# Up products of routed expert tiles from split factors, with the high halves stored over dead tensors

## The edit

The up columns are split like the gate columns, and the up products take three passes from halves. The high halves of 2048 columns for each of 8 experts need twice the room: `whi_main` (1536 columns each: gate and the first half of up) takes the place of the first shared block and what lies beside it, and `whi_last` (512 columns each) lies over the first two buffers of the hidden halves and over `X`, whose chunks are in DRAM by then (`x_stored`). The splits are cut in pieces and ordered anew over steps 16 to 31, with one piece on GpSimd. The attention's tiles are placed anew in the on-chip memory, so the load of the second token tile waits for the last use of the hidden values, the clears of `v1` move from ahead of the tiles to between the sends of tiles 20, 21, 34 and 35, and ScalarE no longer waits for all sends before one step of the attention. The plain copy of the turned tokens (`xT`) is gone.

```diff
+        main, last = (0, GATE_UP), (GATE_UP, 4 * HID)          # GATE_UP = 3 * HID = 1536
+        HI_MID = {29: [(3, 512, 1024)], 30: [(0, 1024, GATE_UP)], 31: [(2, *last)]}
+        HI_END = {16: [(4, *main)], 17: [(5, *main)], 18: [(4, *last)], 19: [(5, *last)], 20: [(3, *last)], 25: [(6, *main)],
+                  26: [(7, *main)], 27: [(6, *last), (7, *last)], 28: [(2, *main), (3, 0, 512)],
+                  29: [(3, 1024, GATE_UP), (0, 0, 1024)], 30: [(1, *main)], 31: [(0, *last), (1, *last)]}
+        LO = {16: [(4, *main)], 17: [(5, *main)], 18: [(4, *last)], 19: [(5, *last)], 20: [(3, *last)], 25: [(6, *main)],
+              26: [(7, *main)], 27: [(6, *last), (7, *last)], 28: [(2, *main)], 29: [(3, *main)], 30: [(0, *main)],
+              31: [(2, *last), (0, *last), (1, *last)]}
-        SPLIT = {16: 3, 17: 4, 18: 5, 25: 6, 26: 7, 28: 2, 29: 0, 30: 1}
...
+            store(2)
             sp.dma_start(W[:, 0, :], w_dram[NSH0]).then_inc(w_loaded[0], 16)
             sp.dma_start(W[:, 1, 0:LATE_COLS], w_dram[NSH0 + 1, :, 0:LATE_COLS]).then_inc(w_loaded[1], 16)
-            store(2)
...
+            pool.wait_ge(whi_ready, nth_hi[(1, GATE_UP)])
+            main_cols = W[:, 1, 0:GATE_UP]
+            pool.tensor_tensor(main_cols.bitcast(F32R), main_cols, hi_cols(1, *main).bitcast(F32), ALU.subtract
+                               ).then_inc(added, 1)
...
+            def split_hi(e, first, end):
                 act.wait_ge(w_loaded[e], 16)
-                if e < 3:
+                if end <= GATE_UP and e < 4:
                     act.wait_ge(h_used, LAST_FIRST_BLOCK)
-                elif e == 3:
+                elif end <= GATE_UP:
                     act.wait_ge(logits_ready, 1)
-                act.copy(W_hi[:, e], W[:, e, 0:KT * HID]).then_inc(whi_ready, 1)
+                elif e < 2:
+                    act.wait_ge(h_used, NU - 1)
+                else:
+                    act.wait_ge(x_stored[e // 2 - 1], 16)
+                    if e == 2:
+                        act.wait_ge(hlo_ready, NU - 1)
+                act.copy(hi_cols(e, first, end), W[:, e, first:end]).then_inc(whi_ready, 1)
...
             def ups(i, p, e):
                 wait(pe, hid_ready, i - 1)
                 for k in range(KT):
-                    at = (KT + k) * HID
-                    last = pe.matmul(up[p][:], xT[p][:, k], W[:, ds(e, 1), at:at + HID], start=(k == 0), stop=(k == KT - 1))
+                    cols = slice((KT + k) * HID, (KT + k + 1) * HID)
+                    whi = W_hi[0][:, ds(e, 1), KT * HID:GATE_UP] if k == 0 else W_hi[1][:, ds(e, 1), :]
+                    pe.matmul(up[p][:], xT_hi[p][:, k], whi, start=(k == 0), stop=False)
+                    pe.matmul(up[p][:], xT_hi[p][:, k], W[:, ds(e, 1), cols].bitcast(F32R), start=False, stop=False)
+                    last = pe.matmul(up[p][:], xT_lo[p][:, k], whi, start=False, stop=(k == KT - 1))
                 last.then_inc(up_ready, 1)
...
-                dve.tensor_copy(xT[p][:].rearrange("p k t -> p (k t)"), x_turned[:, 0:D])
...
+                if i == 1:
+                    sp.wait_ge(h_used, NSH0 * HT * NCH)
                 sp.dma_start(x[p][:], xg_dram[ds(i * 128, 128), :]).then_inc(x_loaded[p], 16)
...
+                if i in (20, 34):
+                    pool.memset(v1[i == 34][:], 0.0)
+                    pool.drain()
+                elif i in (21, 35):
+                    last = pool.memset(v1[i == 35][:, :, :, DH1:DH1 + 1], 1.0)
...
-            for p in range(2):
-                act.wait_ge(y_stored[p], 16 * ((NT + 1 - p) // 2))
             keep((1, "k", 0))
```

More of the change, by code:

```diff
@@ L40 @@
 LATE_COLS = WN - HID
-BELOW_MIDDLE = 8456
+GATE_UP = 3 * HID
+BELOW_ROWS, BELOW_HALVES = 12336, 2208
 LAST_FIRST_BLOCK = NSH0 * HT * NCH - HT
@@ L512, in _, with attention_tiles @@
             finish(PAIRS - 1)
-def attention_tiles(nc):
-    t = {}
+def attention_tiles(nc, t):
     with ExitStack() as ctx:
@@ L523, in attention_tiles @@
         with ExitStack() as place:
[L524 to L527, removed]
+            for p in range(2):
+                sb(f"v1{p}", [128, CH, NH1, 32], F32, place)
+        sb("cb0", [128, HT, 512])
+        sb("cb1", [128, HT, 512])
+        sb("prT2", [128, 4, 128])
         for n, shape in (("bq4", [128, KT]), ("bkm", [128, 2, KT]), ("bvt", [128, D]), ("nmx0", [128, 4, 4]), ("nmx1", [128, 4, 4]),
@@ L566, in attention_tiles @@
                              ("keyT1", [128, KT, CH, 128]), ("keyT0", [128, KT, CH, 128]),
-                             ("v10", [128, CH, NH1, 32]), ("v11", [128, CH, NH1, 32]), ("pen0", [128, CH, 128]),
+                             ("XNT", [128, KT, T]), ("pen0", [128, CH, 128]),
                              ("pen1", [128, CH, 128]), ("w", [128, 3, KT, D]), ("bv", [128, D]), ("bqk", [128, 2, KT])):
@@ L578, in attention_tiles @@
         sb("xn", [128, CH, D])
-        sb("cb0", [128, HT, 512])
-        sb("cb1", [128, HT, 512])
+        sb("hi", [128, KT, T], F32R)
         for n in ("hid0", "hid1"):
@@ L1533, in top1, with shared_feed_forward @@
     dve.drain()
-def shared_feed_forward(nc, block, sems, X, XN, plain, W, W_hi, x_halves, w_dram, under_tokens, raw1, raw1_loaded, shared, rw, eb, h, hstd, cst, home, slots_blank,
+def shared_feed_forward(nc, block, sems, X, XN, plain, middle, W, W_hi, x_halves, w_dram, under_tokens, raw1, raw1_loaded, shared, rw, eb, h, hstd, cst, home, slots_blank,
                         xg_dram, sums, x_stored, slots, slot_weight, tile_expert, tanh_col):
@@ L1551, in shared_feed_forward @@
         two = lambda f, n, *a: [f(f"{n}{p}", *a) for p in range(2)]
-        hhi, hlo = two(sb, "hhi", [128, 512], F32R), two(sb, "hlo", [128, 512], F32R)
+        hhi, hlo = ([middle[n], sb(f"{name}1", [128, 512], F32R)] for n, name in enumerate(("hhi", "hlo")))
         hid1 = sb("hid1", [128, 512])[:]
         hid_of = lambda u: hid1 if u % 2 else plain[u >= NU - U]
-        SPLIT = {16: 3, 17: 4, 18: 5, 25: 6, 26: 7, 28: 2, 29: 0, 30: 1}
-        nth_split = {e: n + 1 for n, e in enumerate(SPLIT.values())}
+        main, last = (0, GATE_UP), (GATE_UP, 4 * HID)
[6 more added lines that the diff above has]
+              31: [(2, *last), (0, *last), (1, *last)]}
+        in_order = [piece for u in range(NU) for table in (HI_MID, HI_END) for piece in table.get(u, [])]
+        nth_hi = {(e, end): n + 1 for n, (e, first, end) in enumerate(in_order)}
+        hi_cols = lambda e, first, end: W_hi[0][:, e, first:end] if end <= GATE_UP else W_hi[1][:, e, first - GATE_UP:end - GATE_UP]
         hrstd = sb("hrstd", [128, B])
@@ L1792, in block1_hi @@
                 act.copy(shared[1][0][:, cols], raw1[:, cols]).then_inc(block_hi, 1)
-            def split_hi(u):
-                e = SPLIT[u]
+            def split_hi(e, first, end):
                 act.wait_ge(w_loaded[e], 16)
-                if e < 3:
+                if end <= GATE_UP and e < 4:
                     act.wait_ge(h_used, LAST_FIRST_BLOCK)
-                elif e == 3:
+                elif end <= GATE_UP:
                     act.wait_ge(logits_ready, 1)
-                act.copy(W_hi[:, e], W[:, e, 0:KT * HID]).then_inc(whi_ready, 1)
+                elif e < 2:
[5 more added lines that the diff above has]
+                act.copy(hi_cols(e, first, end), W[:, e, first:end]).then_inc(whi_ready, 1)
             unscale(LATE[0])
@@ L1812, in _ @@
             for u in range(NU):
+                if u == NU - U:
+                    act.wait_ge(x_stored[0], 16)
                 silu(u)
+                for piece in HI_MID.get(u, []):
+                    split_hi(*piece)
                 keep_hhi(u)
-                if u in SPLIT:
-                    split_hi(u)
+                for piece in HI_END.get(u, []):
+                    split_hi(*piece)
                 if u == 0:
@@ L1987, in add_half, with split_lo @@
                 last.then_inc(y_free, 1)
[L1989 to L1993, removed]
+            def split_lo(e, first, end):
+                dve.wait_ge(whi_ready, nth_hi[(e, end)])
+                cols = W[:, e, first:end]
+                dve.tensor_tensor(cols.bitcast(F32R), cols, hi_cols(e, first, end).bitcast(F32), ALU.subtract
+                                  ).then_inc(wlo_ready, 1)
             dve.reciprocal(hrstd[:], hstd[:])
@@ L2049, in _ @@
                     experts_of_tiles()
-                elif u in SPLIT:
-                    split_lo(u)
+                for piece in LO.get(u, []):
+                    split_lo(*piece)
         def add_last(dve):
@@ L2059, in add_last, with routed_tiles @@
             last.then_inc(y_free, 2)
-        return add_last, late_loaded, wlo_ready, choice_done, h_used, y_free
-def routed_tiles(nc, block, sems, X, W, W_hi, xg_dram, sum_dram, sums, sums_blank, x_stored, tile_expert, cst, y_stored, later, before):
-    add_last, late_loaded, wlo_ready, choice_done, h_used, y_free = before
```

(40 more changed lines are left out.)

## The program it belongs to

```python
def _ffn(x, w1, w2, w3):
    return jax.nn.silu(x @ w1.T) * (x @ w3.T) @ w2.T      # w1: gate, w3: up, w2: down; 256 -> 512 -> 256

shared = sum(_ffn(xf, sw1[i], sw2[i], sw3[i]) for i in range(2))
logits = xf @ router_w.T + expert_bias                     # 8 experts
rw, sel = jax.lax.top_k(logits, 2)
combine = jnp.einsum('tk,tke->te', softmax(rw), one_hot(sel, 8))
for e in range(8):
    out = out + combine[:, e, None] * _ffn(xf, w1[e], w2[e], w3[e])
x = x + tanh(g_ffn[0]) * (out + shared)
```

## Baseline

| | |
|---|---|
| time, median of 3 runs | 874.73 us (873.8 to 875.25) |
| profiled execution: time, span | 878.76 us, 877.0 us |
| PE (TensorE matmul) busy | 777.4 us, 89% |
| DVE (VectorE) busy | 507.2 us, 58% |
| ACT (ScalarE) busy | 392.5 us, 45% |
| POOL (GpSimd) busy | 227.8 us, 26% |
| the 40 slices: PE | 4466389998999999999999888996788999999997 |
| the 40 slices: granted TensorE clock | 9878789999999999999999999999899999999999 |

### One profiled run, no edit

The page is one execution under the profiler, slowest core; times in us unless marked ns, Lnnn a source line. Parts: engine busy times, 40 slices in busy tenths (PEclk is TensorE's granted clock), DMA queues, the critical chain, the costliest instruction groups (busy, mean ns, idle before and its releaser), DMA issues.

```text
span 877.0 us, 14799 instructions
## 1 busy us (share of the span) xinstructions
PE 777.4 (89%) x5188; PEld 604.4 (69%) x5188; DVE 507.2 (58%) x1186; ACT 392.5 (45%) x806; POOL 227.8 (26%) x208
## 2 busy tenths in 40 slices
PE   4466389998999999999999888996788999999997
PEld 3355277787886777777777545655567878888886
DVE  5477865465354333333333488879766665765644
ACT  4468555243243222222222478778655434243222
POOL 0179110026602222222222328575310000000000
PEclk9878789999999999999999999999899999999999
DMA  8357651015251333333322510201004005050040
GB/s 302 125 183 294 227 213 63 1 38 186 90 181 46 61 60 61 79 73 61 61 49 36 158 76 13 73 14 74 1 1 98 1 3 121 0 109 14 16 107 25
DMA packets 37510, 74.44 MB, mean 85 GB/s; under 512 B 4448, under 2 KB 25568, under 8 KB 35680
## 3 DMA queue, kind: packets, MB, share of 16 engines
q1 hardware_dynamic: 30288, 64.16, 22.8%
q0 software_dynamic: 7152, 9.34, 6.7%
HBM read 59.76 MB, written 19.01 MB: 90 GB/s over the span
## 4 chain that ended last, share of the span: by engine, by line
PE 55%; DVE 15%; ACT 8%; DVEq 4%; issue 4%; DMA 2%; SPq 0%; ACTq 0%; POOLq 0%
PE t_y_ps L2177 7%; PE t_up L2159 7%; PE f_y L1732 4%; PE a_turned L972 2%; PE a_proj L849 2%; ACT a_hhi L1138 2%; PE a_score L950 2%; PE a_score L952 2%; PE a_score L951 2%; PE t_gate L2151 2%; PE t_gate L2152 2%; PE t_gate L2150 2%; PE t_h_turned L2166 2%; DVE a_hlo L1428 2%; PE a_turned L876 2%
## 5 line engine op out<-in xcount | busy, mean ns | idle before, releaser
L2128 POOL DMA_INDIRECT sums<-t_y,t_dest x39 | 60.8, 1559 | 156.3 <-DVEq L2250 149.2
L2209 ACT CAST t_xT_hi<-t_x_turned 128x256 fp32r<-128x256 f32 x39 | 14.5, 372 | 150.6 <-PE t_x_turned L2141 150.6
L2177 PEld LDWEIGHTS t_y_ps<-W,t_hidT 128*128 128x128 f32 x312 | 59.4, 191 | 25.1 <-issue 19.2
L2177 PE MATMUL t_y_ps<-W,t_hidT 128*128 x312 | 73.8, 380 | 0.8 <-ACT t_hidT L2219 0.8
L2159 PE MATMUL t_up<-W,t_xT 128*128 x156 | 73.4, 593 | 0.0
L1138 ACT CAST a_hhi<-a_hid 128x512 fp32r<-128x512 f32 x48 | 29.8, 620 | 85.0 <-DVEq L1426 84.2
L1428 DVE TENSOR_TENSOR a_hlo<-a_hid,a_hhi 128x512 fp32r<-128x512 f32 x48 | 33.2, 692 | 35.1 <-ACT a_hhi L1138 35.1
L1127 ACT ACTIVATE a_act_g<-a_score 128x512 f32<-128x512 f32 x48 | 28.6, 596 | 48.2 <-PE a_score L952 47.9
L2238 DVE TENSOR_TENSOR t_hid<-t_act_g,t_up 128x512 f32<-128x512 f32 x39 | 26.8, 688 | 39.5 <-ACT t_act_g L2214 35.1
L805 POOL TENSOR_TENSOR a_sc<-a_sc,a_nmx 128x512 f32<-128x512 f32 x32 | 33.3, 1042 | 54.7 <-DVE a_nmx L1274 54.7
L1087 ACT ACTIVATE a_pr<-a_sc,a_nmx 128x128 f32<-128x128 f32 x128 | 40.8, 391 | 14.0 <-DVE a_nmx L1274 14.0
(11 more groups left out here) (395 smaller groups left out, 2162.4 us busy)
## 6 DMA issues: line engine op xcount, KB each, us to landing
W<-in_w_dram SPq DMA_DIRECT2D x9, 1536.0 KB, 8.3
a_cb<-comb_rows SPq DMA_DIRECT2D x16, 512.0 KB, 7.9
W<-m_rows SPq DMA_DIRECT2D x14, 512.0 KB, 4.6
slot_tokens<-in_blank_rows_dram SPq DMA_DIRECT2D x1, 5031.0 KB, 21.7
t_x<-slot_tokens SPq DMA_DIRECT2D x39, 129.0 KB, 2.5
a_raw<-in_w_dram SPq DMA_DIRECT2D x3, 1536.0 KB, 6.3
X<-in_x_dram SPq DMA_DIRECT2D x4, 512.0 KB, 6.0
ctxT_all<-in_ctxT_dram SPq DMA_DIRECT2D x4, 512.0 KB, 8.5
```

The lines of the kernel that those rows point to most:

```text
L2128: pool.indirect_dma_start(sum_dram, bass.IndirectOffsetOnAxis(ap=dest[p][:, 0:1].bitcast(U32), axis=0), y[p][:], None, compute_op=ALU.add) ...
L2177: last = pe.matmul(y_ps[p][:, 0:D], hidT[p][:, h], W[:, ds(e, 1), at:at + D], start=(h == 0), stop=(h == HT - 1))
```

## On the chip

The kernel now needs 1.1% less time.

The changed kernel takes 865.09 us, the median of four runs (860.68 to 866.33), against 874.33 us before: a ratio of 0.989 with a 95% interval of 0.9866 to 0.9913, so 9.2 us less. Run again with the kernels of the experiments, it took 867.28 us against 874.07, a ratio of 0.9912 (0.9883 to 0.9942). The profiled execution is the fastest of the four and took 860.68 us.

What follows compares the result with a forecast made beforehand. TensorE alone was taken to bound the 39 expert tiles, at 5.49 us each. From 874.7 us, 13.3 came off for the up products and 0.3 and 0.5 were added for splits: 862.2, predicted as 862 us, between 856 and 867.

Steps and rivals of the forecast that it cites:

- a third term of 0.5 us: Shared experts: the step in which VectorE also adds the output may show another 0.5 us under the longer splits.
- A tile's gain: 39 expert tiles: six up matmuls on halves hold 1.38 us instead of 1.72, saving 0.34 a tile, 13.3 us in all.
- The step that failed: Before the first tile: VectorE's three last pieces, about 0.65 us each, against 1.68 us idle, so about 0.3 us shows.
- The gap at 212 to 217 us: Shared experts: TensorE's idle gap and slow stretch at clock 0.53 cost about 6 us; the gap may go, giving 856.
- second gap: Outside the tiles: moved splits and stores may bring another TensorE idle gap with a slow stretch, giving 868 us.
- the way to a slower kernel: Before the tiles: longer ScalarE and VectorE splits open three more gaps, 3 x 6 us, ending about 879; slower has chance 0.03.
- GpSimd's room: In the tiles: GpSimd idles 3.93 us before each send, which leaves about 3.6 us after the change.
- The two clears: Between sends in the tiles: GpSimd's two clears of 128x2048 should be absorbed by the two buffers of y.

## Review

### Why the prediction was right, and which terms of its sum were off

**The main cause.** The kernel is 9.2 us faster because the up products hold TensorE for 1.40 us a tile instead of 1.72, in a stretch where TensorE is the only bound. From the first to the last scaled output the 39 tiles take 194.7 and 195.1 us in two executions, against 206.2 in both of before: 11.1 to 11.5 us less. With the up products alone put back to plain float32 the changed kernel took 877.66 us against 867.28, and with those alone in three passes the old kernel took 865.25 against 874.07. The forecast of 862 us, between 856 and 867, was 3 us too low, from two terms: the tiles gave 2.0 us less than was put, and the passage to them cost 2.2 more; a third term of 0.5 us did not come.

**A tile's gain was right in kind and a little large.** It was priced at 0.34 us for each of 39 tiles, 13.3 us. Measured are 0.32 (5.49 to 5.17 us), and some 11.3 us over the loop. Six matmuls hold 1.40 us and not 1.38. And the up products of the first two tiles run before the first scaled output, so 37 lie in the loop as measured: 37 x 0.32 = 11.8 us, of which single longer tiles take back a little. The Trainium skill, FP8 and Floating Point Precision, "TensorE Precision Notes", says that true FP32 goes through the array in four passes. The trace agrees: a plain 128x512 matmul holds 0.86 us, 3.7 times the 0.23 of one on halves, so the saving is a fifth (0.32 of 1.72 us). Three passes instead of the page's four would make it a quarter, an estimate from the page alone.

**The step that failed was the passage to the tiles.** The forecast let about 0.3 us show there, by VectorE's three last pieces of the splits against its idle time, and took the piece on GpSimd for free. It is not. From the last SiLU of the shared experts to the first scaled output the changed kernel takes 17.3 and 18.0 us, the kernel before 14.8 and 15.4, and the changed kernel without the GpSimd piece 14.6. So some 2.5 us are lost (the means, 17.6 less 15.1), and the one trace without the piece has none of that loss, so the piece is the cause. It runs beside VectorE's low half of the last hidden values, which takes 2.54 us instead of 0.69. TensorE waits 1.4 us for that low half, and its clock falls to half over the first gates (0.43 us each instead of 0.23). Without the piece the clock stays at full. The time without it was 862.20 us against 867.28, of which 3.0 us lie in this stretch (17.6 less 14.6, the mean of two traces against one). The Trainium skill, SBUF — State Buffer, "Who interferes with whom", says that a VectorE instruction with two inputs in SBUF contends with a GpSimd instruction that reads SBUF for a shared port, that the first to be issued holds it for the whole instruction, and that the other blocks. The trace agrees for VectorE: the low half, with two SBUF inputs, is issued at 262.36 while GpSimd subtracts, and ends 0.55 us after it (264.90 against 264.35); the product with a PSUM input, also inside GpSimd's time, is not slowed (0.68 us). That GpSimd, issued at 260.20, itself waits for VectorE's subtraction until 261.03 fits its 4.15 us, but no run has its piece alone.

**The longer splits inside the shared experts cost nothing,** where 0.5 us was put for a step in which VectorE also adds the output. In the changed kernel the SiLUs of steps 16 to 23 follow each other every 4.18 us, as in the kernel before, though VectorE's pieces take 1.75 us instead of 1.23. The SiLU of step 28 comes 1 us late (5.15 us behind the one ahead of it), and by the last step that is made up: from the SiLU of step 16 to the last one it takes 62.8 us in the changed kernel and 62.7 in the execution of the kernel before that has no gap.

**The gap at 212 to 217 us was no part of the kernel.** The forecast named it, TensorE idle and then a stretch at a clock of 0.53, as the least sure point, with 6 us either way. Another execution of the kernel before, of 875.75 us, does not have it, and neither has any trace of a changed one. It made the profiled execution of before longer, and the median of 874.33 us lies below the execution without a gap, so nothing says that any of the 9.2 us is its absence. No second gap came either, and the way to a slower kernel (three more gaps) was not taken.

**GpSimd's room was read too generously, without harm.** It was said to have 3.6 us left between sends. In the changed kernel it waits 106.8 us for sends that have not landed, in 30 tiles, and VectorE now waits for them too, 5.1 us in all; at 5.17 us a tile the sends are nearly as slow as TensorE: where they had to catch up, they went 4.49 and 4.62 us apart. The tile period stays TensorE's. The two clears are absorbed, as was forecast: behind the first one, of 2.39 us, the next send goes 6.62 us after the one ahead (388.69 less 382.07), and no tile near it is longer than 5.18 us. One tile of 5.34 us starts 18 us after the first clear begins, and one of 5.24 us starts 8 us before the second does; what stretches them is not shown.

**What stays open.** Behind the tiles the changed kernel and the two made from it take 387.0 to 389.4 us, the kernel before 390.1 and 391.7; the kernel before with the passes alone takes 393.3 and 387.2. ScalarE's dropped wait was not tried alone, but it shows no gain: from the last scaled output to the first q of the attention the changed kernel takes 19.5 and 19.3 us (21.2 with its up products plain again, 21.0 without GpSimd's piece), the kernel before 19.6 and 21.3, and with the passes alone 19.4 twice. The executions differ by as much in their granted clock: in the longer of the two with the passes alone it was 0.50 for 8 us of the attention. So the 11.3 us of the tiles, less 2.5 of the passage, leave 8.8 us, which meets the 9.2 and the 6.8 measured on two occasions only within such differences. Another place for GpSimd's piece was not tried.

### What to carry to other kernels

Where TensorE alone sets the period of a loop, price a change by what an instruction holds in the chain, times the periods between two landmarks, and test it by that edit alone: it is a steadier number than the total. Then look at the seam ahead of the loop, where the work that pays for the gain was put: an engine that has time there can still block another one, and an idle gap of TensorE can be paid twice, as here, in the gap and in the clock behind it. Before you explain a difference between two spans, see whether each profiled execution is near its kernel's median; a gap that a second trace of the same kernel lacks belongs to the execution.

### What the runs showed of the hardware that was not expected

- VectorE's instruction of 128x512 with two inputs in SBUF ended only behind a GpSimd subtraction of 128x1536 that was issued ahead of it: 2.54 us instead of 0.69, and so in the second trace (2.55). GpSimd's took 4.15 us. If it waited itself for VectorE's subtraction in its first 0.83 us, 3.32 us are left for its own work, which is an estimate.
- The clock fell without one long gap: behind three waits of TensorE of 1.1, 1.4 and 1.3 us the first gates ran at 1.2 GHz, 0.43 us each. In the second trace of the changed kernel it had fallen already behind the first two, of 1.3 and 1.4 us: the four down products behind them held 1.22 us, where twelve at full clock hold 1.43. In the kernel without the GpSimd piece waits of 1.1 and 1.0 us stood there, and the gates ran at 2.4 GHz.
- The same code ran at a granted clock of 0.50 for 8 us of the attention in one execution and at full clock in the same place in another; the stretch around it took 171.1 and 164.7 us. The changed kernel spread over 5.7 and 4.8 us in four runs each, the one with the passes alone over 8.1 in six, the kernel before over 2.6 in 11.
